# Three buffers for the query and key stacks, copies in the order of their parts, and a new order of work on all engines

### What does this kernel compute?

```python
def reference(x, ...):                 # x: 16 batches, 128 features, 250 tokens
    h = tok(x)                         # embedding to 256, times (1 + softmax gate of a relu layer of 512), layer norm
    h = h + attn(layernorm(h))         # latent attention: 16 heads of 16, causal, latent width 128
    h = h + ffn(layernorm(h))          # 8-bit quantised 256 -> 1024 -> 256, gelu; one scale for each whole tensor

# attn: q = x W_dq' W_uq', c = x W_dkv'; scores = q k_eff c' / 4, causal softmax, y = (p c) v_eff
# ffn:  xq = round(x / scale), scale = max|x| / 127; out = (xq wq' + b) * (sw * sx)
```

### Which lines change?

The stacks exist three times. SyncE waits for the shifted scores of batch n - 3 ahead of each part's copies, and takes the parts as queries 0, 1, 2, then keys 0, 1, 2. On every engine the order within a step is another one, queries now ahead of latent and keys, with PSUM banks and the waits that guard them dealt out anew; `y_norm` is computed in place and `masked` is smaller, which makes room for the third stacks. In the second part VectorE makes the integers of two blocks instead of one, turns are placed elsewhere between the matmuls, and GpSimd's sums with b2 wait for the first conversion of block 1.

```diff
+STACKS = 3
-        self.n, self.parity = n, n % 2
+        self.n, self.parity, self.third = n, n % 2, n % STACKS
-        qk_bank = [bank_a[0], bank_a[1]]
+        qk_bank = [bank_a[0], bank_a[0]]
...
             def stacked(b, side, part, there):
+                wait(sp, s_shift_mm, (b.n - STACKS + 1) * HEADS)
                 wait(sp, there[side], b.n + 1)
...
-            for n in range(BATCHES):
-                b = Batch(n)
-                wait(sp, s_shift_mm, (n - 1) * HEADS)
-                stacked(b, 1, 0, s_part1)
-                stacked(b, 1, 1, s_part2)
-                stacked(b, 0, 0, s_part1)
-                stacked(b, 0, 1, s_part2)
-                stacked(b, 1, 2, s_part3)
-                stacked(b, 0, 2, s_part3)
+            def step(p0, p1, p2, p3, p4):
+                if p4:
+                    stacked(p4, 0, 1, s_part2)
+                    stacked(p4, 0, 2, s_part3)
+                    stacked(p4, 1, 0, s_part1)
+                    stacked(p4, 1, 1, s_part2)
+                    stacked(p4, 1, 2, s_part3)
+                if p3:
+                    stacked(p3, 0, 0, s_part1)
+            schedule(step)
...
# TensorE's step, whole, as it is after (p4 is the oldest batch)
+  attend(p4, 0); scores(p3, 1); shifted(p4, 8, 2); queries(p2); shifted(p4, 10, 1); latent(p2)
+  shifted(p4, 11, 1); scores(p3, 2); maxima_t(p3, 0); attend(p4, 1); keys(p2); shifted(p4, 12, 2)
+  embedding_rows(p1); attend(p4, 2); shifted(p4, 14, 2); scores(p3, 3); hidden(p0, 1); shifted(p3, 0, 2)
+  attend(p4, 3); hidden(p0, 0); shifted(p3, 2, 1); value_rows(p2); shifted(p3, 3, 1); attended_rows(p4, 0)
+  shifted(p3, 4, 1); logit(p0, 0); attended_rows(p4, 1); shifted(p3, 5, 1); maxima_t(p3, 1); scores(p2, 0)
+  logit(p0, 1); shifted(p3, 6, 2); norm_t(p1)
# VectorE's
+  attention_rows(p4, 1); max_row(p3, 1); maxima(p2, 0); max_rows(p3, 1); residual(p4); gate_max(p0)
+  maxima(p2, 1); minus_maxima(p2, 0); split(p1, 0); residual_moments(p4); max_row(p2, 0); maxima(p2, 2)
+  split(p1, 1); max_rows(p2, 0); gated(p0); gated_moments(p0); maxima(p2, 3); centred(p0); normalise(p0)
+  minus_maxima(p2, 1); norm1_moments(p0); norm2_range(p4); attention_rows(p3, 0)
# ScalarE's
+  hidden(p0, 1); exponentials(p3, 1, 1); attended(p4, 1); exponentials(p3, 2, 1); hidden(p0, 0); value_rows(p2)
+  exponentials(p3, 3, 3); norm1(p1); exponentials(p3, 6, 2); norm_t(p1); exponentials(p3, 8, 1); gate(p0)
+  exponentials(p3, 9, 1); first_part(p1, 0); exponentials(p3, 10, 1); latent(p1); second_part(p1, 0)
+  exponentials(p3, 11, 1); attended(p3, 0); first_part(p1, 1); exponentials(p3, 12, 2); second_part(p1, 1)
+  exponentials(p3, 14, 2); norm2(p4); exponentials(p2, 0, 1)
# GpSimd's
+  third_part(p2, 1); inverse_root(p1, 0); inverse_root(p1, 1); third_part(p1, 0); inverse_root(p4, 2)
...
+FIRST = 2
...
-            for m in range(1, BLOCKS):
+            for m in range(FIRST, BLOCKS):
...
             pool.wait_ge(g_scale_s, 4)
+            pool.wait_ge(g_q, converted(1, 0))
             for n in range(2 * BLOCKS):
...
             def first_integers():
                 dve.wait_ge(f_scale, 2)
-                dve.tensor_scalar(integers_at(0, 0), rows_of(0), n2_inv[0:TT, 0:1], None, ALU.mult)\
-                    .then_inc(f_first, 1)
-                dve.wait_ge(f_first, 1)
-                dve.tensor_copy(integers_at(0, 1), integers_at(0, 0)).then_inc(f_first, 1)
+                for m in range(FIRST):
+                    dve.tensor_scalar(integers_at(m, 0), rows_of(m), n2_inv[0:TT, 0:1], None, ALU.mult)\
+                        .then_inc(f_first, 1)
+                    dve.wait_ge(f_first, 2 * m + 1)
+                    dve.tensor_copy(integers_at(m, 1), integers_at(m, 0)).then_inc(f_first, 1)
...
# VectorE's copies of the turned block (before: h in (0, 4)) and TensorE's turns (before: h in (0, 3))
+                    if s + 1 < SUPERS and h in (0, 2):
+                        turned(2 * (s + 1) + h // 2)
+                        transposed(2 * (s + 1) + h // 2)
```

More of the change, by code:

```diff
@@ L176, in attention @@
         rest = sb("rest", [P, 2, KC, SEQ])
-        q_stack = [sb(f"q_stack{i}", [P, HEADS, COLS], BF16) for i in range(2)]
-        k_stack = [sb(f"k_stack{i}", [P, HEADS, COLS], BF16) for i in range(2)]
+        q_stack = [sb(f"q_stack{i}", [P, HEADS, COLS], BF16) for i in range(STACKS)]
+        k_stack = [sb(f"k_stack{i}", [P, HEADS, COLS], BF16) for i in range(STACKS)]
         values = [sb(f"values{i}", [TT, TILES, HEADS, SLOT]) for i in range(2)]
@@ L181, in attention @@
         neg_max = sb("neg_max", [TT, 2, TILES, MAX_HEADS, 2], BF16)
-        masked = sb("masked", [TT, GH, TILES, SEQ], BF16)
+        masked = sb("masked", [TT, GH, TT + SEQ], BF16)
         probs = [sb(f"probs{i}", [TT, 3, GH, TT]) for i in range(2)]
@@ L221, in attention @@
         hid_bank = [bank_a[1], bank_a[0]]
-        qk_bank = [bank_a[0], bank_a[1]]
[L223 to L226, removed]
+        qk_bank = [bank_a[0], bank_a[0]]
+        row_bank = [ps_y, bank_a[0]]
+        logit_bank = bank_a[1]
+        emb_bank = bank_a[1]
+        norm_bank = bank_a[0]
         latent_bank = bank_a[1]
-        value_bank = bank_a[1]
+        value_bank = bank_a[0]
         s_x = [sem(f"s_x{i}") for i in range(4)]
@@ L278, in attention @@
         s_values = sem("s_values")
-        s_stack = [sem(f"s_stack{i}") for i in range(2)]
+        s_stack = [sem(f"s_stack{i}") for i in range(STACKS)]
         s_score_mm = sem("s_score_mm")
@@ L298, in attention @@
         N_TOK, N_ATT, N_FFN, N_BIAS = 3, 6, 4, 2
-        N_CONST, N_PICK, N_PAD, N_PARTS, N_HX = 15, 4, 3, 8, 3
+        N_CONST, N_PICK, N_PAD, N_PARTS, N_HX = 15, 2 * STACKS, 3, 8, 3
         STACK_DMAS = 2 * TERMS
@@ L332, in stacked @@
                     if (Q_PART, K_PART)[side][t] == part:
-                        stack = (q_stack, k_stack)[side][b.parity]
+                        stack = (q_stack, k_stack)[side][b.third]
                         sp.dma_start(stack[t * HEAD_DIM:(t + 1) * HEAD_DIM, :, :],
-                                     parts[:, side, part, :, :]).then_inc(s_stack[b.parity], 16)
-            for n in range(BATCHES):
-                b = Batch(n)
-                wait(sp, s_shift_mm, (n - 1) * HEADS)
-                stacked(b, 1, 0, s_part1)
-                stacked(b, 1, 1, s_part2)
-                stacked(b, 0, 0, s_part1)
-                stacked(b, 0, 1, s_part2)
-                stacked(b, 1, 2, s_part3)
-                stacked(b, 0, 2, s_part3)
+                                     parts[:, side, part, :, :]).then_inc(s_stack[b.third], 16)
+            def step(p0, p1, p2, p3, p4):
[8 more added lines that the diff above has]
+            schedule(step)
         @block.gpsimd
@@ L379, in _ @@
             pool.wait_ge(s_slots, 4)
-            for i in range(2):
+            for i in range(STACKS):
                 rows = k_stack[i][MAX_ROW:MAX_ROW + MAX_ROWS, :, :].rearrange("p (g j) n -> p g j n", j=MAX_HEADS)
@@ L412, in step @@
                     third_part(p2, 1)
-                    third_part(p2, 0)
                 if p1:
+                    inverse_root(p1, 0)
                     inverse_root(p1, 1)
-                if p0:
-                    inverse_root(p0, 0)
+                    third_part(p1, 0)
                 if p4:
@@ L488, in first_part @@
                 wait(act, s_qk_mm[side], b.n + 1)
-                wait(act, s_stack[1 - b.parity], 16 * STACK_DMAS * ((b.n + 1) // 2))
+                wait(act, s_stack[(b.n - 1) % STACKS], 16 * STACK_DMAS * ((b.n - 1) // STACKS + 1))
                 act.activation(parts[:, side, 0, :, 0:SEQ], qk_bank[side][:, 0:KC * SEQ], ACT.Copy)\
@@ L532, in step @@
                 if p0:
-                    hidden(p0, 0)
+                    hidden(p0, 1)
+                if p3:
+                    exponentials(p3, 1, 1)
                 if p4:
                     attended(p4, 1)
+                if p3:
+                    exponentials(p3, 2, 1)
                 if p0:
-                    hidden(p0, 1)
-                if p3:
-                    exponentials(p3, 0, 2)
+                    hidden(p0, 0)
                 if p2:
@@ L542, in step @@
                 if p3:
-                    exponentials(p3, 2, 2)
+                    exponentials(p3, 3, 3)
                 if p1:
@@ L546, in step @@
                 if p3:
-                    exponentials(p3, 4, 2)
+                    exponentials(p3, 6, 2)
                 if p1:
@@ L550, in step @@
                 if p3:
-                    exponentials(p3, 6, 2)
+                    exponentials(p3, 8, 1)
                 if p0:
@@ L558, in step @@
                 if p3:
-                    exponentials(p3, 8, 2)
+                    exponentials(p3, 9, 1)
+                if p1:
+                    first_part(p1, 0)
+                if p3:
+                    exponentials(p3, 10, 1)
                 if p1:
@@ L565, in step @@
                         integer_weights(1)
```

(158 more changed lines are left out.)

16 lines of the change are left out of this document (3 added, 13 removed).

### What does the profiler show before the change?

One profiled execution on the slowest core, in us unless ns is written; L12 is line 12 of the kernel. 1 busy time (PEld: TensorE's weight loads), 2 busy tenths in 40 slices (PEclk: granted clock), 3 DMA queues, 4 the chain that ended last, 5 costly groups with the idle time before them and its releaser, 6 DMA issues. The chain is left out here.

```text
span 692.8 us, 11983 instructions
## 1 busy us (share of the span) xinstructions
PE 514.7 (74%) x3854; PEld 398.8 (58%) x3854; DVE 462.2 (67%) x1789; ACT 329.4 (48%) x661; POOL 127.7 (18%) x169
## 2 busy tenths in 40 slices
PE   3865879696877969696969696877849483885782
PEld 2643657575666748575757575665737362331682
DVE  5163848395857667585859495857768384688991
ACT  0213437273636445463736363635437163586850
POOL 6002101020202011120202020202111011700950
PEclk8787889798989888898989798989888697798897
DMA  9307243443616070707153343617072500000132
GB/s 275 116 1 91 45 47 50 44 59 35 77 17 91 2 92 1 92 19 75 30 63 51 42 61 33 80 13 92 2 93 33 60 1 2 0 1 0 35 105 99
DMA packets 38640, 36.81 MB, mean 53 GB/s; under 512 B 3862, under 2 KB 38067, under 8 KB 38579
## 3 DMA queue, kind: packets, MB, share of 16 engines
q1 hardware_dynamic: 37602, 35.00, 35.1%
q10 hardware_dynamic: 976, 1.05, 0.5%
HBM read 6.77 MB, written 4.10 MB: 16 GB/s over the span
## 5 line engine op out<-in xcount | busy, mean ns | idle before, releaser
L472 ACT ACTIVATE probs<-ps_t 125x375 f32<-125x375 f32 x256 | 117.0, 488 | 190.7 <-PE ps_t L1046 188.3
L735 DVE CUSTOM_DVE_ANT_0 masked<-ps_s,causal 125x125 bf16<-125x125 f32 x256 | 58.8, 288 | 136.0 <-PE ps_s L1017 135.5
L1016 PE MATMUL ps_s<-k_stack,q_stack 96*125 96x125 bf16 x256 | 57.3, 253 | 102.0 <-DMA q_stack<-parts 102.0
L397 POOL TENSOR_TENSOR rstd<-var_eps,minus_half 125x2 f32<-125x2 f32 x48 | 32.8, 693 | 463.0 <-DVE var_eps L692 322.6
L1016 PEld LDWEIGHTS ps_s<-k_stack,q_stack 96*125 96x125 bf16 x256 | 39.9, 159 | 111.5 <-DMA q_stack<-parts 97.4
L739 DVE CUSTOM_DVE_ANT_0 masked<-ps_s,causal 125x250 bf16<-125x250 f32 x256 | 91.3, 413 | 0.0
L1042 PE MATMUL ps_t<-q_stack,k_stack 112*125 112x250 bf16 x256 | 76.9, 301 | 4.1 <-issue 2.3
L950 PE MATMUL bank_a<-w_sb,hid_t 128*125 128x256 f32 x256 | 79.9, 468 | 0.0
L1046 PE MATMUL ps_t<-diagonal,ident_bf 125*125 125x250 bf16 x256 | 74.8, 292 | 0.0
L950 PEld LDWEIGHTS bank_a<-w_sb,hid_t 128*125 128x125 f32 x256 | 58.6, 241 | 14.1 <-issue 3.8
L1017 PE MATMUL ps_s<-k_stack,q_stack 96*125 96x250 bf16 x256 | 59.2, 311 | 0.0
(11 more groups left out here) (159 smaller groups left out, 1027.9 us busy)
## 6 DMA issues: line engine op xcount, KB each, us to landing
k_stack<-parts SPq DMA_DIRECT2D x96, 128.0 KB, 4.8
q_stack<-parts SPq DMA_DIRECT2D x96, 128.0 KB, 6.7
out<-h SPq DMA_DIRECT2D x16, 250.0 KB
n_rows<-f_w_t SPq DMA_DIRECT2D x2, 1024.0 KB
x_sb<-x SPq DMA_DIRECT2D x2, 750.0 KB, 9.9
n_rows<-w_t ACTq DMA_DIRECT2D x1, 512.0 KB, 3.5
w_sb<-w_t SPq DMA_DIRECT2D x1, 512.0 KB
x_sb<-x SPq DMA_DIRECT2D x1, 375.0 KB, 8.8
```

What stands on the lines that cost most here:

```text
L472: act.activation(probs[g % 2][:, :, j, :], ps_t[0:TT, h % 2, 0:3 * TT], ACT.Exp, scale=HEAD_DIM ** -0.5).then_inc(s_exp, 1)
L735: dve.tensor_tensor_reduce(masked[:, j, 0, 0:TT], ps_s[0:TT, 0, j * TT:(j + 1) * TT], causal[:, TT:SEQ], 1.0, LOWEST, ALU.add, ALU.max, sc ...
L1016: pe.matmul(ps_s[0:TT, 0, j * TT:(j + 1) * TT], q[:, 0:TT], k[:, 0:TT], start=True, stop=True)
```

### How fast was the old version?

| | us |
|---|---|
| median of 3 runs (lowest to highest) | 694.44 (692.05 to 696.11) |
| profiled execution, its own time | 694.56 |
| its span in the trace | 692.8 |
| mean granted TensorE clock, of full speed | 0.861 |
| busy in the span: TensorE, VectorE, ScalarE, GpSimd | 514.7, 462.2, 329.4, 127.7 |
| busy in the 100 us from 200 to 300: TensorE, VectorE, ScalarE | 81.48, 70.43, 50.57 |
| first scores of a batch wait for a copy, 200 to 400 us | 36.9, in 6 waits, longest 6.5 |
| the second part, from its first instruction on the chain of waits to the end | 583.1 to 692.8 |

### What happened to the run time?

Faster: a run takes 18.7% less time than it did.

The kernel after takes 563.87 us (median of 4 runs, 561.74 to 567.80) against 693.63 us before: a ratio of 0.813, 95% interval 0.808 to 0.819. The prediction was 616 us, with 590 as the lower end of its range: the way was right and the size was not.

The account below looks back on a forecast made before the run. The prediction took TensorE, with one wait per batch for copies, to bound the attention part. Savings of 75 us there and 5 us in the feed-forward part, less 2 us of drain, gave 694.4 - 78 = 616 us, range 590 to 652.

Parts of the forecast that it names:

- The wait nearly vanishes: Attention part: third stack and queries' copies issued earlier start the 15 us burst some 4 us earlier, nearly ending TensorE's 102.0 us wait.
- A batch held at 27 to 27.5 us by the passing of scores and maxima between TensorE and VectorE: Attention part: scores and maxima going back and forth keep a batch at 27 to 27.5 us, saving 75 us in all.
- TensorE's 25 us without the hole: Attention part: TensorE's own 26.5 us a batch, less the slow stretch, leaves about 25 us.
- the surcharge: Attention part: time above TensorE's about 25 us for scores and maxima going back and forth, giving 27 to 27.5 us a batch.
- the 14.5 batches of the forecast: Attention part: 5.2 us saved from each of some 14.5 batches, 75 us.
- a costlier start and end of the first part: Attention part: the forecast had the longer drain of the new order give back some 2 us.
- VectorE's 23 us a batch: Attention part: VectorE needs 23 us of work for each batch.
- The slower stretch behind the hole costs 1.5 us: Attention part: behind TensorE's wait the same matmul takes 0.42 us instead of 0.27, a slower stretch of some 1.5 us.
- 5 us from the second part: Feed-forward part: second block's integers moved from GpSimd to VectorE, earlier turns and b2 sums out of the way save 5 us.
- The slower kernel by three new waits for maxima: Attention part: TensorE waits for VectorE's maxima at three places a batch, 7 us in all, ending at about 705 us; slower 0.05.

### Why was the prediction right in its direction and wrong in its size?

**Main cause.** The change made the kernel faster by 130 us, some 116 of them in the first part, because the 12 copies of a batch now begin 15.8 us ahead of the first scores that need them, and the burst takes about 15 us from its first issue to the scores' start. Before, it began 8.9 us ahead of the time at which TensorE was free for them. TensorE's waits for copies fell from 102.0 to 12.6 us, and a batch in the steady stretch from 32.45 to 23.94 us: the wait itself was 6.2 of these 8.5 us, and the rest was matmuls behind it that ran at the lower granted clock.

**The wait nearly vanishes: right, by more than the forecast's own numbers gave.** It had the burst start some 4 us earlier, which against a slot of 8.9 us and a burst of 15 leaves a hole of 2 us; measured, it starts 6.9 us earlier against the time at which the scores are due. The third stack and the order of the copies are both needed: with two stacks instead of three the kernel took 673.8 us, with the old order of the copies 634.4 us, and the old kernel with only the third stack 638.2 us, each with a hole of 2 to 6 us left in every steady batch. That the engines' new order is needed too is likely, not shown: in the old order the queries are ready after the keys, but no run had the third stack and queries first without it.

**A batch held at 27 to 27.5 us by the passing of scores and maxima between TensorE and VectorE: wrong, and this is the step that failed.** The forecast took TensorE's 25 us without the hole and added over 2 us for these hand-overs. No such time was to be seen. A batch takes 23.94 us; from 200 to 400 us VectorE works 95.6% of the time, TensorE all the time that the trace shows, and TensorE's waits for maxima are none there and about 4 us in the whole span. In the new order other work of both engines lies between a group's scores and the next use of its maxima, which fits, but was not tried apart. TensorE's own work is 23.92 us a batch at the full clock, as the old kernel with matmuls added in its hole shows once these are taken off: that alone fills the batch. So of the 3.3 us between 27.25 and 23.94 about 2.2 are the surcharge, which was not taken from any row, and 1.1 the 25 that should have been 23.9. Over the 14.5 batches of the forecast the 3.3 us make 48 us, about as much as the 52 by which it missed; the second part's 9 us more and a costlier start and end of the first part (about 8 us by difference, 14.5 x 8.51 - 115.7, where the forecast had 2) partly cancel. VectorE's 23 us a batch were a fair bound, and the batch came within 1 us of it.

**The slower stretch behind the hole costs 1.5 us: too small.** Before, TensorE worked 4.35 us at the granted level of 1.2 GHz behind the hole, and a third of the next 3.5 us (clock 0.84): about 5.5 us, of which half, 2.7 us, would be lost if all of it went with the clock. Adding 50 unused matmuls in the hole of the old kernel kept the clock at 1.00 and took the time from 690.5 (the old kernel, measured again) to 660.1 us, 2.0 us a batch. So the hole cost between a third and nearly a half of its own 6.2 us again. TensorE's 26.5 us of "busy" before held this slower work: 26.5 less the 23.92 at the full clock is 2.6 us, where the forecast took off 1.5. The Trainium skill, "TensorE: Matmul & The Clock Gate", Part 1 (The HAM clock gate), says of this that "the default state is throttled, and activity releases the throttle"; the added matmuls, which change activity and nothing else on the copies' path, agree. The same section puts the ramp's cost at under 1% of a typical kernel's span, speaking of the ramp at a kernel's start; here the clock fell and rose once per batch, and filling the holes saved 30 of 690 us.

**5 us from the second part: too small.** Its changes bring 10.7 us when put back alone, 13.7 by the two traces. The second block's integers left GpSimd as forecast, 2.2 us on GpSimd for 1.1 on VectorE. Larger was what the forecast had put into a remainder. By the chains the stretch up to the end of the second range is 7.0 us shorter; the integers explain about 1 of them, and the rest may be the turns' new places, which were not tried apart. Behind the second range it is 6.7 us: GpSimd's sums with b2 ran beside VectorE's first conversions, whose casts took 1,426 ns, and 419 ns once the sums waited; four of them are 4.0 us. The Trainium skill, "GPSIMD Engine Reference", section 1 (Specifications), lists GpSimd's SBUF interfaces as shared with VectorE, with contention for some of VectorE's instructions; the casts' times, 1,426 and 419 ns, agree.

**The slower kernel by three new waits for maxima: did not come.** The forecast gave it 0.05.

### What carries over to other kernels?

For a burst of transfers measure two times: from the first issue to the last landing, and from the first issue to the moment the user is due. The difference is the hole, and one freed buffer, one reordered queue or one earlier producer may each close only part of it: here a third buffer alone brought 52 us, and with the new orders as well the first part gained 116. When a hole on TensorE closes, take the stretch at the lower granted clock behind it off the busy time too, and then set the batch by the busiest engine; add a surcharge for hand-overs only if a row shows one.

### What did the runs show of the hardware?

TensorE and VectorE ran 200 us in a row with 100 and 95.6% of the time at work and a fixed order on each. The order of issues in one DMA queue was worth 70 us: the 12 copies took about as long in either order (15.0 against at most 15.8 us to the scores), but a wait at the queue's head for keys kept ready queries standing for 4 us. And an idle TensorE could be made cheaper by giving it useless work: 50 matmuls in 5.5 us of each batch's wait made the old kernel 4.5% faster.
